# Reordering the start of a one-core language-model layer: where the Gram products, the counts and the weight pieces stand

**Profile.** One profiled execution on the slowest core, in us unless ns is written; L12 is line 12 of the kernel. 1 busy time (PEld: TensorE's weight loads), 2 busy tenths in 40 slices (PEclk: granted clock), 3 DMA queues, 4 the chain that ended last, 5 costly groups with the idle time before them and its releaser, 6 DMA issues.

```text
span 561.9 us, 10509 instructions
## 1 busy us (share of the span) xinstructions
PE 531.1 (95%) x4277; PEld 356.3 (63%) x4277; DVE 335.7 (60%) x600; ACT 263.3 (47%) x432; POOL 226.5 (40%) x210
## 2 busy tenths in 40 slices
PE   6888789999989998999999999999899999999995
PEld 4755576656765676657665676567665766567773
DVE  6898687668863458335853576346933585254214
ACT  2666357853564154623662356415462365233321
POOL 2422140264644545444754454454534474020002
PEclk9988799999999999999999999999999999999999
DMA  8939310201212022201230111202220121000101
GB/s 283 411 133 327 123 41 1 77 1 39 57 59 78 0 76 76 78 1 38 77 110 6 38 57 58 78 2 74 77 77 0 38 76 38 2 1 1 37 1 37
DMA packets 19760, 39.20 MB, mean 70 GB/s; under 512 B 3489, under 2 KB 4097, under 8 KB 19073
## 3 DMA queue, kind: packets, MB, share of 16 engines
q1 hardware_dynamic: 17200, 33.03, 16.8%
q0 software_dynamic: 1792, 4.33, 2.9%
q10 hardware_dynamic: 720, 1.18, 0.6%
HBM read 32.93 MB, written 5.60 MB: 69 GB/s over the span
## 4 chain that ended last, share of the span: by engine, by line
PE 74%; DVE 9%; DMA 5%; issue 5%; ACT 3%; POOL 3%; DVEq 0%; SPq 0%; POOLq 0%; ACTq 0%
PE bank L1476 25%; PE bank L1466 25%; PE bank L1433 7%; PE bank L1514 6%; PE bank L1374 4%; DMA dn_raw<-in_down 3%; DVE fin L1052 2%; DVE up_raw L909 1%; PE bank L1278 1%; POOL stage L432 1%; PE bank L1232 1%; DVE stage L936 1%; PE bank L1240 1%; DMA nwc<-in_norm_w 1%; DVE rz L945 1%
## 5 line engine op out<-in xcount | busy, mean ns | idle before, releaser
L1010 DVE TENSOR_TENSOR sq_hl<-sqr,sq_hl 128x512 f16<-128x512 f32 x64 | 52.0, 813 | 106.4 <-ACT sq_hl L551 106.4
L1476 PE MATMUL bank<-up_raw,sq_hl 128*128 128x512 f16 (+1 forms) x510 | 110.3, 367 | 0.5 <-DVE up_raw L909 0.5
L671 ACT ACTIVATE relu<-bank 128x512 f32<-128x512 f32 x64 | 38.1, 596 | 136.4 <-PE bank L1466 136.4
L439 POOL TENSOR_TENSOR ph<-stage,ph 128x512 f16<-128x512 f32 x48 | 58.5, 1218 | 88.4 <-ACT stage L634 87.7
L1476 PEld LDWEIGHTS bank<-up_raw,sq_hl 128*128 128x128 f16 x510 | 49.2, 98 | 51.7 <-issue 1.7
L1466 PE MATMUL bank<-xt,dn_raw 128*128 128x256 f16 x576 | 70.8, 273 | 0.0
L432 POOL TENSOR_TENSOR stage<-lnc,stage 128x512 f32<-128x512 f32 x48 | 65.1, 1371 | 7.7 <-DMA stage<-tok_max 7.5
L1466 PEld LDWEIGHTS bank<-xt,dn_raw 128*128 128x128 f16 x576 | 55.8, 98 | 8.1 <-issue 1.7
L633 ACT ACTIVATE ph<-stage 128x512 f16<-128x512 f32 x48 | 30.0, 626 | 51.7 <-DVE stage L936 51.1
L425 POOL TENSOR_TENSOR yt_hl<-yn,yt_hl 128x512 f16<-128x512 f32 x15 | 17.3, 1156 | 81.9 <-ACT yt_hl L551 81.9
L1374 PE MATMUL bank<-oht,sc_hl 128*128 128x256 f16 x256 | 41.4, 278 | 7.6 <-DVE stage L936 6.5
(11 more groups left out here) (256 smaller groups left out, 810.8 us busy)
## 6 DMA issues: line engine op xcount, KB each, us to landing
stage<-tok_max SPq DMA_DIRECT2D x48, 256.0 KB, 3.4
up_raw<-in_up SPq DMA_DIRECT2D x4, 1024.0 KB, 14.5
dn_raw<-in_down SPq DMA_DIRECT2D x2, 2048.0 KB, 13.3
out_rows<-fin SPq DMA_DIRECT2D x14, 256.0 KB, 2.0
ex_raw<-in_proj_t ACTq DMA_DIRECT2D x4, 256.0 KB, 4.6
dn_raw<-in_wq SPq DMA_DIRECT2D x1, 1024.0 KB, 8.6
dn_raw<-in_wk SPq DMA_DIRECT2D x1, 1024.0 KB, 10.1
ph<-in_wv SPq DMA_DIRECT2D x1, 1024.0 KB, 12.3
```

Of the source, the lines that this page charges most:

```text
L439: nc.gpsimd.tensor_tensor(ph[:, 1, pr, :], stage[:, i % STAGES], ph[:, 0, pr, :], ALU.subtract).then_inc(s_pl, 1)
L671: nc.scalar.activation(relu[:, n % 2], psU[n % 2][:, :], ACT.Relu, scale=2.0 ** -(XSHIFT + RSHIFT)).then_inc(s_relu, 1)
L1010: nc.vector.tensor_tensor(sq_hl[:, n % RING, 1], sqr[:, n % 2], sq_hl[:, n % RING, 0], ALU.subtract).then_inc(s_sl, 1)
L1476: last = mm(dst, sq_hl[:, n % RING, h, t], dn_w(2 * i + half_, b)[:, cols], start=i == 0 and half_ == 0 and h == b, stop=i == UNITS - 1 an ...
```

**Timings so far.**

| what | before |
|---|---|
| median of 3 runs | 562.01 us (559.77 to 564.12) |
| profiled execution | 563.98 us, span 561.9 us |
| TensorE busy | 531.1 us, 95% of the span |
| VectorE busy | 335.7 us, 60% |
| ScalarE busy | 263.3 us, 47% |
| GpSimd busy | 226.5 us, 40% |
| TensorE busy of 56 to 70 us | 10.96 of 14 us, granted clock 0.76 of full speed |
| TensorE busy of 86 to 100 us | 13.91 of 14 us, granted clock 1.00 |
| DMA share of 14 to 28 us | 1.02, 411 GB/s |

**Computes.**

```python
h = rms_norm(rms_norm(emb[ids]) * w @ proj.T)
a = layernorm(h)
h = h + softmax(causal(q(a) @ k(a).T * 32**-0.5)) @ v(a) @ Wo + bo      # 16 heads of 32
r = layernorm(h)
top = top_k(r @ gate_w, 2).sum()                                       # one number a row
f = square(relu(r @ up_w)) @ down_w + (r @ expert_weight) * top        # 512 -> 2048 -> 512
out = h + layernorm(f) * gamma + beta
```

**Patch.**

- The descending positions are no longer copied from int32 to float16 on ScalarE (`desc`); VectorE reads the integers, before the sum of squares of the embedding instead of behind it. The norm weight is loaded from ScalarE's queue, and the token product waits for each of four scaled blocks instead of all four.
- In the attention of group 0, the Gram product of the down weights goes behind the output product, in three parts around the turned rows; the counts of groups 2 and 3 and some filler products (`keep_busy`) go ahead of the output product. The scale sums are written to another bank, and the wait for them moves from the second up product to the first down product.
- VectorE splits the first weight piece ahead of the maxima, scales the values before the first addition, and takes residual and normalisation of the first rows ahead of pieces 2 and 3. GpSimd adds beta to the first rows four steps later.
- In groups 1 to 7 VectorE does the division of the next group (`normalise(0, a)`) in step 2 and the finished rows (`finish`) in step 3, instead of both in step 2, finished rows first.

```diff
 # ScalarE queue / SyncE queue
-            sp.dma_start(nwc[:, :], norm_w...).then_inc(ld["nw"], 16)
+            act.dma_start(nwc[:, :], norm_w...).then_inc(ld["nw"], 16)
             nc.scalar.preload_act_table_set("natural_log")
...
             for k in range(KC):
-                last = copy(embc[:, k], psS[:, k * P:(k + 1) * P], nwc[:, k:k + 1])
-            last.then_inc(s_embc, 1)
-            act.wait_ge(s_iot, 3)
-            copy(desc, desc_i).then_inc(s_desc, 1)
+                copy(embc[:, k], psS[:, k * P:(k + 1) * P], nwc[:, k:k + 1]).then_inc(s_embc, 1)
...
             piece_high(0)
+            piece_high(1)
             nc.scalar.preload_act_table_set("natural_log_exp_and_others")
             max_columns(0)
-            piece_high(1)
 # GpSimd
-            pool.wait_ge(s_desc, 1)
+            pool.wait_ge(s_fdh, 1)
             nc.gpsimd.memset(mhl[:, :, :], 0.0).then_inc(s_mz, 1)
...
-                    if i == 2 and g == 0:
-                        pool.wait_ge(ld["gam"], 32)
-                        for j in range(TILES):
-                            row_plus_beta(j, 0)
...
                     if i == 5 and g == 0:
+                        pool.wait_ge(ld["gam"], 32)
+                        pool.wait_ge(s_sl, 4)
+                        for j in range(TILES):
+                            row_plus_beta(j, 0)
 # VectorE
-            dve.wait_ge(ld["emb"], 16)
-            link(square_sum(st0[:, 0:1], emb_sb[:, :], scrap))
-            dve.wait_ge(s_iot, 2)
-            nc.vector.tensor_copy(iota_v[:, :], iota_vi[:, :])
-            link(nc.vector.tensor_scalar(st0[:, 1:2], st0[:, 0:1], EPS_RMS / DM, EPS_RMS * EPS_RMS, ALU.mult, ALU.add))
             dve.wait_ge(s_oht, 4)
-            dve.wait_ge(s_desc, 1)
-            link(nc.vector.tensor_tensor_reduce(out=first_scrap, in0=oht[:, :], in1=desc, scale=1.0, scalar=0.0,
+            dve.wait_ge(s_iot, 3)
+            link(nc.vector.tensor_tensor_reduce(out=first_scrap, in0=oht[:, :], in1=desc_i, scale=1.0, scalar=0.0,
                                                 op0=ALU.mult, op1=ALU.max, accum_out=fd[:, :]))
             nc.vector.tensor_copy(fdh[:, :], fd[:, :]).then_inc(s_fdh, 1)
             link(nc.vector.tensor_tensor(fdp[:, :], fd[:, :], vneg[:, :], ALU.add))
+            dve.wait_ge(ld["emb"], 16)
+            link(square_sum(st0[:, 0:1], emb_sb[:, :], scrap))
+            nc.vector.tensor_copy(iota_v[:, :], iota_vi[:, :])
+            link(nc.vector.tensor_scalar(st0[:, 1:2], st0[:, 0:1], EPS_RMS / DM, EPS_RMS * EPS_RMS, ALU.mult, ALU.add))
...
+            piece_low(0)
             dve.wait_ge(s_mz, 1)
             split_max(0)
             dve.wait_ge(s_sum, 3)
             scales(VL, GA + 1, psZ[:, 2:4])
+            dve.wait_ge(s_scl, 3)
+            nc.vector.tensor_scalar(val[:, :], val[:, :], scl[:, VL:VL + 1], None, ALU.mult).then_inc(s_val, 1)
             for i in range(PAIRS):
                 add_counts(i, 0, alone_bank[i % 4])
-                if i == 0:
-                    nc.vector.tensor_scalar(val[:, :], val[:, :], scl[:, VL:VL + 1], None, ALU.mult).then_inc(s_val, 1)
-            piece_low(0)
             piece_low(1)
             normalise(0, 0)
...
             split_max(1)
+            residual(0, 0, psA)
             piece_low(2)
-            link(nc.vector.tensor_scalar(gt_hl[:, 0], rawg[:, :, :], scl[:, GA:GA + 1], None, ALU.mult))
-            nc.vector.scalar_tensor_tensor(gt_hl[:, 1], ...).then_inc(s_gts, 1)
-            piece_low(3)
-            residual(0, 0, psA)
             layer_norm(0, 0)
             residual(1, 0, psZ)
             low_x(0, 0, psX)
             layer_norm(1, 0)
+            piece_low(3)
             low_x(1, 0, psS)
+            link(nc.vector.tensor_scalar(gt_hl[:, 0], rawg[:, :, :], scl[:, GA:GA + 1], None, ALU.mult))
+            nc.vector.scalar_tensor_tensor(gt_hl[:, 1], ...).then_inc(s_gts, 1)
...
-            distinct(1, bank[1])
-            diagonal(0, bank[0], ssq[:, DN:DN + 1], y[:, 1])
+            diagonal(0, bank[1], ssq[:, DN:DN + 1], y[:, 1])
+            add_counts(0, 1)
             diagonal(1, psU[1], ssq[:, EX:EX + 1], y[:, 1])
+            distinct(1, bank[0])
             nc.vector.tensor_copy(carrier[:, :], half[:, 0:1]).then_inc(s_ss, 1)
-            add_counts(0, 1)
             piece_low(4)
+            routed_scales()
             add_counts(1, 1)
-            routed_scales()
             piece_low(5)
...
             for g in range(1, GROUPS):   # steps i of a group
                     low_square(i, g)
+                    if more and i == 2:
+                        normalise(0, a)
...
-                    if i == 2:
+                    if i == 3:
                         for j in range(TILES):
                             finish(j, before)
-                    if more and i == 2:
-                        normalise(0, a)
 # TensorE
-            pe.wait_ge(s_embc, 1)
             for k in range(KC):
+                pe.wait_ge(s_embc, k + 1)
                 pe.wait_ge(ld[f"proj{k}"], 16)
                 last = mm(psA[:, :], embc[:, k], pj_sb[:, k], start=k == 0, stop=k == KC - 1)
...
-            keep_busy(psS, 6)
+            keep_busy(psS, 9)
             pe.wait_ge(s_scl, 2)
             pe.wait_ge(s_ss, 3)
             mm(psZ[:, 2:4], ones[:, :], ssq[:, VL:GA + 1], start=True, stop=True).then_inc(s_sum, 1)
+            keep_busy(psS, 3)
...
                 # up_pair
-                if n == 1:
-                    pe.wait_ge(s_scl, 4)
                 # down_pair, group 0
-                    pe.wait_ge(s_idm, 2)
+                    pe.wait_ge(s_scl, 4)
...
             attend_whole(1, 0, tuple(enumerate(part_banks)))
-            pe.wait_ge(ld["dn"], 32)
-            gram(bank[0], lambda k: dn_blk[:, k], IC, range(0, 2))
+            unseen_counted(2, bank[0])
+            unseen_counted(3, bank[0])
+            keep_busy(psU[0], 5)
             attention_out(0, 0, psA)
             attention_out(1, 0, psZ)
             split_max_turned(1, psU[0])
-            unseen_counted(2, bank[1])
+            pe.wait_ge(ld["dn"], 32)
+            gram(bank[1], lambda k: dn_blk[:, k], IC, range(0, 1))
             turn_rows(0, 0, psX)
-            unseen_counted(3, bank[1])
-            gram(bank[0], lambda k: dn_blk[:, k], IC, range(2, KC)).then_inc(s_gram, 1)
+            gram(bank[1], lambda k: dn_blk[:, k], IC, range(1, 3))
             turn_rows(1, 0, psS)
+            gram(bank[1], lambda k: dn_blk[:, k], IC, range(3, KC)).then_inc(s_gram, 1)
             pe.wait_ge(ld["ex"], 16)
             gram(psU[1], lambda k: ex_blk[:, k], KC, range(KC)).then_inc(s_gram, 1)
-            pe.wait_ge(s_gts, 1)
...
                     up_pair(i, g)
                     if g == 0 and i == 0:
+                        pe.wait_ge(s_ss, 4)
+                        mm(bank[0][:, 0:2], ones[:, :], ssq[:, EX:DN + 1], start=True, stop=True).then_inc(s_sum, 1)
+                        pe.wait_ge(s_gts, 1)
                         gate_logits(g)
-                        pe.wait_ge(s_ss, 4)
-                        mm(psU[1][:, 0:2], ones[:, :], ssq[:, EX:DN + 1], start=True, stop=True).then_inc(s_sum, 1)
```

More of the change, by code:

```diff
@@ L143, in tower @@
         desc_i = h1b[:, :, :, :].rearrange("p a j n -> p (a j n)").bitcast(I32)
-        desc = fin[:, :, :].rearrange("p j n -> p (j n)").bitcast(F16)
         first_scrap = y[:, :, :].rearrange("p j n -> p (j n)").bitcast(F16)
@@ L230, in tower @@
             "s_con", "s_one", "s_mz", "s_iot", "s_sel", "s_dve", "s_act"))
-        s_idh, s_idb, s_oht, s_desc, s_fdh, s_fb, s_fbs, s_pm = (sem(n) for n in (
-            "s_idh", "s_idb", "s_oht", "s_desc", "s_fdh", "s_fb", "s_fbs", "s_pm"))
+        s_idh, s_idb, s_oht, s_fdh, s_fb, s_fbs, s_pm = (sem(n) for n in (
+            "s_idh", "s_idb", "s_oht", "s_fdh", "s_fb", "s_fbs", "s_pm"))
         s_ohp, s_scan, s_lnr, s_uns, s_lnc, s_idm, s_idi = (sem(n) for n in (
@@ L317, in _ @@
             load(emb_sb[:, :], emb, "emb")
-            sp.dma_start(nwc[:, :], norm_w.rearrange("(k p) -> p k", p=P), allow_slow_non_contiguous=True).then_inc(ld["nw"], 16)
             load(wq_sb, rows(wq), "wq")
@@ L552, in copy @@
                 return nc.scalar.activation(dst, src, ACT.Copy, scale=scale)
+            act.dma_start(nwc[:, :], norm_w.rearrange("(k p) -> p k", p=P), allow_slow_non_contiguous=True).then_inc(ld["nw"], 16)
             nc.scalar.preload_act_table_set("natural_log")
@@ L1070, in _ @@
             split_max(1)
+            residual(0, 0, psA)
             piece_low(2)
-            link(nc.vector.tensor_scalar(gt_hl[:, 0], rawg[:, :, :], scl[:, GA:GA + 1], None, ALU.mult))
-            nc.vector.scalar_tensor_tensor(gt_hl[:, 1], rawg[:, :, :], scl[:, GA:GA + 1], gt_hl[:, 0], ALU.mult,
-                                           ALU.subtract).then_inc(s_gts, 1)
-            piece_low(3)
-            residual(0, 0, psA)
             layer_norm(0, 0)
@@ L1080, in _ @@
             layer_norm(1, 0)
```

(8 more changed lines are left out.)

**Estimate beforehand.** TensorE was taken as the bound: idle at the start behind the Gram product and its load, later waiting on VectorE's additions, busy almost throughout from 86 us. Start about 7.5 plus groups 4: 562 − 11.5 = 550.5 us, range 545.5 to 556.5.

**After the run.** Change in run time: -1.2%.

The changed kernel takes 554.92 us (553.41 to 555.99), against 561.07 us before in the same comparison: ratio 0.9879, 95% interval 0.9845 to 0.9913. That is 6.2 us less between the medians, 6.8 by the ratio. The forecast was 550.5, 11.5 less: the time lies inside the range, but only a little over half of the forecast gain came, and the two parts of the sum came out the other way round.

A forecast was written before the change was run, and what follows sets the result against it.

The forecast's parts named there:

- the two parts of the sum: Start up to the first products, about 7.5 us less; every later group, 4 us less.
- Groups: Later groups: division ahead of the finished rows brings the next score's addition about 1.4 us earlier; 4 of 6.5 us taken.
- the product should start near 57 and end near 62.5: Group 0's attention output product, with the Gram behind and counts as filler: 6.5 us earlier.
- a first weight piece ahead of the maxima costs nothing: Start, VectorE: the piece costs 1.2 us and comes back before the division, so 0.
- Pieces between residual and normalisation: Start, first rows: weight pieces put between these two steps give back about 0.5 us of the gain.
- The integer order: Start: removes an ACT copy of 1.79 us; counted as 0.5 us, since weights still stream at full DMA share.
- Beta moved, scales' wait moved: Start: beta off a weight piece, 1.9 us scales' wait off the second up product; another 1.0 us beyond what overlaps.

**Why the prediction was right in its time and wrong in its shares.**

**The main cause of the measured gain is the order of the groups, not the start.** The forecast was 11.5 us less: 7.5 from the start of the kernel, 4 from the later groups. With the order of the groups alone changed, the kernel took 557.1 us against 561.6, 4.5 us less (ratio 0.9926, 0.9897 to 0.9954). With the start alone changed it took 559.65 us, 2.0 less (0.9967, 0.9935 to 0.9998). Together they took 554.92 us against 561.07, ratio 0.9879. That this lies inside the forecast's range of 545.5 to 556.5 is owed to the width of the range: the larger of the two terms, the start, gave about a quarter of its figure.

**Groups: right in mechanism, a little too low.** TensorE waited six times, 6.5 us in total, for an addition on VectorE that stood behind the finished rows (two instructions, 1.40 us where they ran undisturbed and up to 3.34) and the division. With the division first, those waits fell to 0.8 us in the changed kernel and to 0.2 us where only this was changed. The forecast took 4 of the 6.5, on the ground that other engines would hold some of it. In the traces none did, and 4.5 us were measured, with an interval that holds the 4. The finished rows now stand ahead of an addition for which TensorE does not wait.

**Start, the main step that failed: "the product should start near 57 and end near 62.5".** Moving the Gram product of the down weights and its load off the way of the attention output product was right in kind: with the Gram alone put back ahead, the output product ended near 68.5 us, as before (68.99), 4.0 us later than in an execution without it whose operands came within 0.2 us of the same time. The length of the product was right too: 5.35 us in the changed kernel, against 6.35 before, where the granted clock was 0.50 until about 65 us. But the product began at 60.74 us, not 57, because it then waited for its own operands. Its first low halves are written by GpSimd, in the kernel before until 58.03 us and in the changed kernel only until 60.68 (before, then changed):

```profile
56.88 1.15 POOL L425 TENSOR_TENSOR yt_hl<-yn,yt_hl 128x512 f16<-128x512 f32 x1 [11.12 <-ACT yt_hl L551]
59.52 1.16 POOL L423 TENSOR_TENSOR yt_hl<-yn,yt_hl 128x512 f16<-128x512 f32 x1 [12.18 <-ACT yt_hl L549]
```

The forecast read where the last operand came (59.74) and took the first ones to be there by 57. That did not hold even in the kernel before, and the forecast did not follow what the same change puts ahead of them.

**That a first weight piece ahead of the maxima costs nothing was the mis-sized term.** It was booked as 1.2 us on VectorE that come back before the division: 0. The first score came 3.1 us after the sum of squares instead of 1.9; from the last addition to the division there was only 0.45 us to win back (2.4 to 1.9), since the division then waits for ScalarE's inverse sums. And between the product of the sums and the first scores TensorE stood idle for 1.5 us instead of 1.0, and the scores then ran at half the clock: granted 0.50 from about 45 to 51.5 us, 1.2 instead of 2.4 GHz. With the first pieces back in their old order the scores ran at 1.00, the output product began at 57.37 us and ended near 62.7, which is where the forecast had it (57 and 62.5). All four traces with the pieces ahead of the maxima show half clock at the first scores, for 3 to 7 us; the two with the old piece order in the changed start show none. The kernel before had it in one of two traces, but there it cost nothing, since TensorE waited for the load afterwards. So the link of piece order and clock rests on few executions; the cost of the half clock does not: with identical instructions up to there the first down product started at 84.00 us in one execution, where the scores were slow until 51.5 us, and at 82.41 in another, where they were slow until about 48.4. The Trainium skill, page "TensorE: Matmul & The Clock Gate", Part 1, says that the number of products at the low clock varies between runs of the same kernel; these two traces, with the same instructions so far, agree (6.8 and 3.4 us at half clock).

**Pieces between residual and normalisation: booked at 0.5, measured 2.4.** From the end of the output product to the first up product the kernel before took 6.64 us and the changed one 9.02. The piece itself is the smaller part. VectorE's low half of piece 2 (1.28 us) now stands between the first rows' variance and their normalisation, where VectorE had idled for 0.69 us in the kernel before: 0.5 us, what was booked. Beside it GpSimd's inverse root for these rows took 1.55 us instead of 0.58, and VectorE waited another 0.47 us for it (before, then changed):

```profile
68.46 0.58 POOL L403 TENSOR_TENSOR rsx<-vex,half 128x1 f32<-128x1 f32 x1 [9.62 <-DVE vex L979]
65.57 1.55 POOL L401 TENSOR_TENSOR rsx<-vex,half 128x1 f32<-128x1 f32 x1 [4.07 <-DVE vex L974]
```

The largest part is a hand-over. The low half of piece 3 now comes late on VectorE; ScalarE's piece 5 overwrites the place of piece 3 and must wait for it; and ScalarE has piece 5 in its program ahead of the copy of the second turned rows, so that copy started at 73.09 us though the rows were turned at 71.5. With that piece put behind the copy, the way took 7.77 us, 1.25 less.

**The integer order: booked at 0.5, nothing seen of it in the traces; it was not timed alone.** In the profiled execution the statistics of the token table came 1.0 us earlier (12.77 to 11.73), but in two others with the changed start they came at 13.3 and 13.4, behind a token product that lasted 5.8 us. And the sum of squares ahead of the maxima ended at 42.2 to 42.9 us in the six traces with the changed start, against 42.0 and 43.1 in the two with the old one. In the profiled execution the counts on TensorE ran at half clock and took 3.54 us instead of 1.93; in another TensorE waited 0.6 us for the output weights.

**Beta moved, scales' wait moved: right, a little too low.** From the first up product to the first down product the changed kernel takes 8.89 us against 10.46, 1.6 less, where 1.0 was forecast. Of the lead of 2.1 us at the first down product 0.5 was gone by 118 us: GpSimd's low halves came 0.3 us late for a product. Beta now meets another piece (1.28 us alone, 3.85 beside it), which stands on the chain of waits ahead of them; that it is the cause was not tested.

**What the start was worth without the two hand-overs.** With the first pieces as before and piece 5 behind the copy, the kernel took 550.52 us (against 561.45 before, ratio 0.981, 0.9769 to 0.9851) and the first down product started 7.1 us earlier than in the kernel before, which is the size of the forecast's 7.5. So the forecast named a gain that was there, and missed that two moves of the same change took most of it back, partly through the clock. At the first down product the traces split it as follows: 84.00 us in the changed kernel, 82.41 with the same instructions and a shorter half clock, 80.63 with the first pieces as before and full clock, 78.98 with piece 5 moved as well, so about 1.6, 1.8 and 1.7 us. In time, 4.4 us between the medians of two comparisons, the split is not settled: each move alone was timed in one run only.

**What to carry to other kernels.**

When a wait is taken off the path, the next thing to look up is when the operands behind it come, in the changed order and not in the old one; here load and Gram had held a product from 54.5 to 62.6 us, and taking them away moved its start by only 1.9, since its operands came at 60.7. A weight conversion that is passed between two engines in turn is part of both programs: moving one half moves the other engine's wait, and what stands behind that. The cheapest gain was an exchange of two tasks of one engine so that the one another engine waits for goes first, and the other to a place where TensorE waits for nothing behind it.

**What the runs showed of the hardware that was not expected.**

The granted clock of the first scores decided about 1.6 us of the start between executions with the same instructions, and between half and full clock TensorE did 12 against 21 products in the same 2 us. VectorE's pieces and GpSimd's work slow each other where they meet: a piece of 1.28 us took 3.38 and 3.85 beside the additions of beta, and GpSimd's inverse root of one column took 1.55 us beside a piece and 0.55 alone. The Trainium skill, page "GPSIMD Engine Reference", section 1, Specifications, has the two share their interfaces to SBUF, with contention where VectorE reads two SBUF inputs; the pieces read two, and these rows agree. Reading int32 instead of float16 beside a float16 operand cost VectorE's maximum over 2048 positions nothing: 2.29 us both ways.
